# A third pair of residual buffers, and a new order of copies and splits in the drain of an attention and expert kernel

## The diff under test

There are three pairs of residual buffers in place of two. The third lies in space that was free and partly under the first-layer weights of expert 1. The load of a pair is issued one odd step (two steps) sooner, and the load of expert 1's rounded first-layer weights moves from step 57 to step B - 1. At step B ScalarE copies the last graph's probabilities and inverse sums before it normalises graph B - 3. VectorE, which split the attended values of the last two graphs into rounded and rest part, now splits those of the last three; ScalarE and GpSimd no longer do so for graph B - 3.

```diff
-        sb("free", [P, 2304], F32, s1)
+        xu = [sb("xu2", [P, 2, 2, D], F32, s1)]
+        sb("free", [P, 768], F32, s1)
...
-        xu = [sb(f"xu{p}", [P, 2, 2, D], F32, s1) for p in range(2)]
+        xu = [sb(f"xu{p}", [P, 2, 2, D], F32, s1) for p in range(2)] + xu
...
+        def third(n):
+            return (n // 2) % 3
+
+        def stored(p):
+
+            return (PAIRS - p + 2) // 3
...
             def load_residual(t):
-                sp.dma_start(xu[t % 2][:, :, 0, :], x[2 * t:2 * t + 2].rearrange("g n d -> n g d")).then_inc(xu_loaded[t % 2], 16)
+                sp.dma_start(xu[t % 3][:, :, 0, :], x[2 * t:2 * t + 2].rearrange("g n d -> n g d")).then_inc(xu_loaded[t % 3], 16)
...
-                if h % 2 == 1 and 2 <= t < PAIRS:
+                if h % 2 == 1 and 2 <= t + 1 < PAIRS:
                     for g in range(2):
-                        sp.wait_ge(xu_stored[t % 2][g], 16 * (t // 2))
-                    load_residual(t)
+                        reached(sp, xu_stored[(t + 1) % 3][g], 16 * ((t + 1) // 3))
+                    load_residual(t + 1)
...
-                if h == FIRST + 2 * PIECES + 4:
-                    load_w1_hi(1)
...
+            def load_under_residuals():
+
+                for g in range(2):
+                    act.wait_ge(xu_stored[2][g], 16 * stored(2))
+                act.wait_ge(ut_mm, B - 4)
+                load_w1_hi(1)
...
-                if 0 <= h - 2 < B - 2:
+                if 0 <= h - 2 < B - 3:
                     round_o(h - 2)
...
-                if has(h - 3):
+                if has(h - 3) and h != B:
                     normalise_x1(h - 3)
...
+                if h == B:
+                    take_inverse(h - 1)
+                    normalise_x1(h - 3)
                 if h == B - 1:
+                    load_under_residuals()
                     load_under_scores()
                     round_ut(0, 0, 0)
...
-                if has(h - 1):
+                if has(h - 1) and h != B:
                     take_inverse(h - 1)
...
-                if 0 <= h - 2 < B - 2:
+                if 0 <= h - 2 < B - 3:
                     rest_of_o(h - 2)
...
-                if n >= B - 2:
+                if n >= B - 3:
                     dve.wait_ge(ot_done, n + 1)
                     reached(dve, wo_mm, n - 1)
                     nc.vector.tensor_copy(flat(ot_hi[g][:]), flat(ot[g][:])).then_inc(ot_hi_done, 1)
```

More of the change, by code:

```diff
@@ L210, in gnn_moe_kernel @@
         x_loaded = [sem(f"x_loaded{p}") for p in range(2)]
-        xu_loaded = [sem(f"xu_loaded{p}") for p in range(2)]
+        xu_loaded = [sem(f"xu_loaded{p}") for p in range(3)]
         adj_loaded = [sem(f"adj_loaded{p}") for p in range(2)]
-        xu_stored = [[sem(f"xu_stored{p}{g}") for g in range(2)] for p in range(2)]
+        xu_stored = [[sem(f"xu_stored{p}{g}") for g in range(2)] for p in range(3)]
         ut_stored = [sem(f"ut_stored{g}") for g in range(2)]
@@ L409, in _ @@
                     reached(sp, u_done, n + 1)
-                    sp.dma_start(xu_dram[n], xu[slot(n)][:, n % 2]).then_inc(xu_stored[slot(n)][n % 2], 16)
+                    sp.dma_start(xu_dram[n], xu[third(n)][:, n % 2]).then_inc(xu_stored[third(n)][n % 2], 16)
                     if n < B - 1:
@@ L417, in _ @@
             for g in range(2):
-                for p in range(2):
-                    sp.wait_ge(xu_stored[p][g], 16 * (B // 4))
+                for p in range(3):
+                    sp.wait_ge(xu_stored[p][g], 16 * stored(p))
                 sp.wait_ge(ut_stored[g], 16 * (B // 2 - g))
@@ L585, in transpose_u @@
                 for c in range(DC):
-                    last = nc.tensor.transpose(bank[3][:, c * N:(c + 1) * N], xu[slot(n)][:, n % 2, 1, c * P:(c + 1) * P], ident[:])
+                    last = nc.tensor.transpose(bank[3][:, c * N:(c + 1) * N], xu[third(n)][:, n % 2, 1, c * P:(c + 1) * P], ident[:])
                 last.then_inc(ut_mm, 1)
@@ L764, in normalise_x1 @@
             def normalise_x1(n):
-                p, g = slot(n), n % 2
+                p, g = third(n), n % 2
                 reached(act, rs2_ready, n + 1)
@@ L930, in _ @@
                     for g in range(2):
-                        act.wait_ge(xu_stored[0][g], 16 * (B // 4))
+                        act.wait_ge(xu_stored[0][g], 16 * stored(0))
                     activate(0, 0, choice(0, 0))
-                if has(h - 3):
+                if has(h - 3) and h != B:
                     normalise_x1(h - 3)
@@ L1080, in add_output_bias @@
             def add_output_bias(n):
-                p, g = slot(n), n % 2
-                reached(pool, xu_loaded[p], 16 * (pair(n) // 2 + 1))
+                p, g = third(n), n % 2
+                reached(pool, xu_loaded[p], 16 * (pair(n) // 3 + 1))
                 nc.gpsimd.tensor_tensor(xu[p][:, g, 0, :], xu[p][:, g, 0, :], bo_wide[:], ALU.add).then_inc(xbo_done, 1)
             for h in STEPS:
-                if 0 <= h - 2 < B - 2:
+                if 0 <= h - 2 < B - 3:
                     rest_of_o(h - 2)
```

## The computation

```python
def gnn(x, adj, Wq, Wk, Wv, bv, Wo, bo):          # x: [64, 128, 384], already layer-normed
    q, k, v = x @ Wq.T, x @ Wk.T, x @ Wv.T + bv   # 12 heads of 32
    a = einsum('bnhd,bmhd->bhnm', q, k) * 384 ** -0.5 + adj[:, None]
    a = where(all(a == 0, axis=-1)[..., None], -inf, a)
    o = einsum('bhnm,bmhd->bnhd', nan_to_num(softmax(a)), v)
    return o @ Wo.T + bo

def ffn(x, router_w, router_b, w1, b1, w2, b2, ln_g, ln_b):   # x: layer-normed
    gate = softmax of the top 2 of (x.mean(axis=1) @ router_w.T + router_b)
    h = [gelu, silu, mish, gelu](einsum('bld,edh->belh', x, w1) + b1)
    y = einsum('be,beld->bld', gate, einsum('belh,ehd->beld', h, w2) + b2) + x
    return layernorm(y) * ln_g + ln_b

x = x + gnn(layernorm(x), adj)
x = x + ffn(layernorm(x))
```

## Baseline

| What | Value |
|---|---|
| time, median of 3 runs | 1637.24 us (1636.73 to 1639.28) |
| the profiled execution: its time, its span | 1636.18 us, 1633.9 us |
| TensorE matmul busy | 1587.6 us, 97% |
| VectorE, ScalarE, GpSimd busy | 1210.2 us, 970.6 us, 687.0 us |
| 200 to 400 us: matmul busy, granted clock | 200.00 us, 1.00 |
| 680 to 700 us: matmul busy, granted clock | 9.88 us, 0.83 |
| 700 to 720 us: matmul busy, granted clock | 14.22 us, 0.83 |
| 720 to 740 us: matmul busy, granted clock | 17.61 us, 1.00 |
| 740 to 800 us: matmul busy, granted clock | 57.37 us, 1.00 |

### One profiled run, no edit

One profiled execution on the slowest core, in us unless ns is written; L12 is line 12 of the kernel. 1 busy time (PEld: TensorE's weight loads), 2 busy tenths in 40 slices (PEclk: granted clock), 3 DMA queues, 4 the chain that ended last, 5 costly groups with the idle time before them and its releaser, 6 DMA issues.

```text
span 1633.9 us, 46196 instructions
## 1 busy us (share of the span) xinstructions
PE 1587.6 (97%) x12720; PEld 1523.8 (93%) x12721; DVE 1210.2 (74%) x3750; ACT 970.6 (59%) x2883; POOL 687.0 (42%) x1106
## 2 busy tenths in 40 slices
PE   7999999999999999779999999999999999999998
PEld 7999999999999999779999999999999999999997
DVE  5788878888788888657766666776777867677776
ACT  6899999989888888663433333443444434344442
POOL 4787888877787777541111111111111111111112
PEclk9999999999999999989999999999999999999999
DMA  6333333344444434662111122121211111211211
GB/s 198 137 116 121 124 111 113 124 149 163 162 147 155 154 123 143 229 258 94 45 59 60 60 60 60 59 60 60 60 59 47 55 60 60 60 59 56 64 45 45
DMA packets 93517, 163.94 MB, mean 100 GB/s; under 512 B 10304, under 2 KB 73792, under 8 KB 92096
## 3 DMA queue, kind: packets, MB, share of 16 engines
q1 hardware_dynamic: 91664, 145.01, 27.2%
q10 hardware_dynamic: 1584, 15.73, 2.6%
HBM read 96.22 MB, written 64.49 MB: 98 GB/s over the span
## 4 chain that ended last, share of the span: by engine, by line
PE 90%; DVE 3%; issue 2%; ACT 2%; DMA 1%; DVEq 1%; POOL 1%; ACTq 0%; POOLq 0%; SPq 0%
PE bank L480 69%; PE bank L554 5%; PE bank L689 5%; PE bank L507 3%; PE bank L577 3%; PE bank L594 2%; PE bank L586 1%; PE bank L563 1%; DMA xu_scratch<-xu 1%; DVE inverse L1413 1%; DVE half_t L1406 1%; DVE inverse L1409 1%; ACT at_hi L974 0%; DVEq L1290 0%; ACT inverse L981 0%
## 5 line engine op out<-in xcount | busy, mean ns | idle before, releaser
L480 PE MATMUL bank<-w_hi,ut_in 128*128 x1536 | 421.7, 342 | 0.4
L480 PE MATMUL bank<-w_both,at_hi 128*128 x1524 | 388.7, 335 | 8.9 <-DVE at_lo L1378 8.9
L761 ACT ACTIVATE prob<-att,heads 128x128 f32<-128x128 f32 x768 | 297.8, 398 | 12.6 <-DVE heads L1142 10.7
L480 PEld LDWEIGHTS bank<-w_both,at_hi 128*128 128x128 f32 x1524 | 274.4, 188 | 13.7 <-issue 13.7
L480 PEld LDWEIGHTS bank<-w_hi,ut_in 128*128 128x128 f32 x1536 | 280.0, 188 | 1.1 <-issue 1.1
L480 PE MATMUL bank<-w_lo,ut_in 128*128 x768 | 257.1, 335 | 0.0
L480 PE MATMUL bank<-w_both,at_lo 128*128 x762 | 255.0, 335 | 0.0
L974 ACT ACTIVATE at_hi<-bank,gate_col 128x384 fp32r<-128x384 f32 x254 | 133.8, 578 | 198.6 <-PE bank L689 196.6
L900 ACT ACTIVATE hid<-hid 128x384 f32<-128x384 f32 x192 | 95.0, 527 | 254.2 <-DVE hid L1299 252.5
L1299 DVE TENSOR_TENSOR hid<-bank,b_wide 128x384 f32<-128x384 f32 x256 | 130.7, 552 | 119.3 <-PE bank L480 112.7
L1378 DVE SCALAR_TENSOR_TENSOR at_lo<-bank,gate_col,at_hi 128x384 fp32r<-128x384 f32 x254 | 144.7, 611 | 95.6 <-ACT at_hi L974 95.3
(11 more groups left out here) (140 smaller groups left out, 3507.5 us busy)
## 6 DMA issues: line engine op xcount, KB each, us to landing
xu_scratch<-xu SPq DMA_DIRECT2D x64, 384.0 KB, 2.3
xz<-xu_scratch SPq DMA_DIRECT2D x64, 384.0 KB, 3.2
x_in<-in_x SPq DMA_DIRECT2D x32, 384.0 KB, 3.4
xu<-in_x SPq DMA_DIRECT2D x32, 384.0 KB, 4.2
ut_scratch<-ut_out SPq DMA_DIRECT2D x64, 192.0 KB, 1.9
ut_in<-ut_scratch SPq DMA_DIRECT2D x64, 192.0 KB, 2.4
out_dram<-xz SPq DMA_DIRECT2D x64, 192.0 KB, 1.9
w_lo<-in_L_ffn_w SPq DMA_DIRECT2D x4, 1152.0 KB, 6.1
```

The source lines that it names most:

```text
L480: last = nc.tensor.matmul(acc, lhs[c][a], rhs[c][b], start=start and n == 0, stop=stop and n == len(terms) - 1)
L761: nc.scalar.activation(prob[g][:, hh, :], att[g][:, head, :], ACT.Exp, bias=neg_max[g][:, head:head + 1], scale=-1.0, accum_out=row_sum[g] ...
```

## Timing with the edit

About level: a run takes 0.46% less time than it did.

| What | Before | After |
|---|---|---|
| time, median of 5 runs each | 1637.40 us (1636.73 to 1639.28) | 1629.78 us (1629.32 to 1633.20) |
| ratio after / before, 95% interval | | 0.9954 (0.9942 to 0.9965) |
| the profiled execution: its time, its span | 1636.18 us, 1633.9 us | 1629.46 us, 1627.5 us |
| 680 to 700 us: matmul busy, granted clock | 9.88 us, 0.83 | 12.89 us, 0.99 |
| 700 to 720 us: matmul busy, granted clock | 14.22 us, 0.83 | 17.74 us, 0.93 |

The account below looks back on a forecast made before the run. The drain's chain, through GpSimd's residual wait and then graph 61's store, was taken to bound the gain: 7.4 + 0.6 - 0.9 - 3.0 = 4.1 us, so 1633.1 us. Predicted 1633.0 us, 8 times in 10 within 1629.0 to 1636.3.

Parts of the forecast that it names:

- Where the change acts: Attention stage: no gain, TensorE busy all 200 us of 200 to 400 us; only the drain, about 680 to 740 us, can gain.
- The wait for the residual load: Drain: GpSimd's 7.45 us wait for the last pair but one's load goes, as it is issued at an idle time; 7.4 us off.
- TensorE's clock: Drain: TensorE no longer falls to the lower clock (mean 0.83 there); about 0.6 us more gained.
- The split on VectorE delays the last exponentials: Drain: graph 61's split on VectorE delays its next maxima, hence ScalarE's last exponentials; 0.9 us lost.
- The copies of the last probabilities: Drain: copying them first removes about 1 us of TensorE's 2.76 us wait, but the chain does not run there.
- The moved weight load queues ahead of graph 61's store: Drain: 1152 KB of first-layer weights go ahead of the store, at about 400 GB/s; 3.0 us lost.
- The rival of the prediction: Drain: transfers do not start sooner with the rest, so 3.0 us and 0.9 us come undiluted, 1641 us; slower given 0.05.
- The other case that it named: Drain: graph 61's store does not queue behind the added weights; gain 7 us or more, no separate chance given.

## Afterwards

### Why the prediction was right, and where its sum was too small

The change made the kernel 7.6 us faster (1637.40 to 1629.78 us); 4 us were forecast. The main cause is one wait of the queue that issues the transfers. With two pairs of residual buffers the load of the last pair but one (pair 30) needed the buffer of pair 28, and waited 8.3 us until the store of that pair's last rows had landed; the store was caught in a burst of weight loads. So the residual load left at 678.32 us, into the next burst, and GpSimd, with the rest of the drain behind it, waited 7.45 us for it. With three pairs of buffers, each load at its old step and the old order of copies and splits the kernel took 1628.73 us (ratio to the kernel before 0.9958, interval 0.9944 to 0.9972). With this one wait added to it, it took 1636.20 us (ratio 0.9994, interval 0.9975 to 1.0012).

- **Where the change acts.** The prediction said that the attention stage before the drain gains nothing, since TensorE is busy for all of 200 to 400 us. It is so after as well (200.00 us of 200), and the gain arises between 680 and 720 us.
- **The wait for the residual load, 7.4 us.** The size was right: GpSimd's step starts 6.48 us sooner in an execution that came to the drain 1.01 us later, together 7.5 us. The prediction laid it to a load issued two steps sooner, at an idle time, and that is how it went in the full change: the load left at 649.91 us and landed in 3.4 us. But the sooner step is not needed. With three pairs and each load at its old step the kernel took 1628.73 us, no slower than the full change; there the load left at 670.27 us, into the first burst, and was in time all the same. What both have in common is the buffer, by which the load no longer waits for a store that was just issued. The prediction did not name that wait.
- **TensorE's clock, 0.6 us.** Graph 59's normalised rows come 6.45 us sooner and graph 60's 6.83 us, so 0.4 us came from TensorE and what feeds it between them. The granted clock of 680 to 700 us rose from 0.83 to 0.99, and that of 700 to 720 us from 0.83 to 0.93. How much of the 0.4 us is the clock's was not separated.
- **The split on VectorE delays the last exponentials, 0.9 us.** From graph 60's rows (6.83 us sooner) to graph 61's (714.44 to 708.42 us, 6.02 us sooner) 0.8 us are lost, close to the forecast. The traces of the other kernels bear it out: the rows of graph 61 come 9.3 to 9.6 us after those of graph 60 in the three kernels with the new order, and 8.6 us after them in three of the four with the old one. The fourth, with the old wait put back, has 9.6 us too, so the order is not all that can lengthen this stretch.
- **The copies of the last probabilities, 1 us off TensorE's wait, but not on the chain.** The wait went from 2.76 to 1.67 us, and the last output projection ended 8.0 us sooner (723.6 to 715.6 us). The time did not follow, as forecast: with the new order undone and the rest kept the kernel took 1630.01 us, and with the new order alone, without the third pair, 1638.94 us (ratio to before 1.0009, interval 0.9994 to 1.0023).
- **The moved weight load queues ahead of graph 61's store, 3.0 us.** This term of the sum was wrong. The store was in flight for 8.19 us against 9.07 us before. With the moved load left out altogether the store took 8.69 us, and the kernel 1630.85 us, no faster than with it. The prediction took 1152 KB at 400 GB/s as time that the store must stand in line. By the trace they were not in line ahead of it at all: the moved load went out at 697.51 us, 4.0 us ahead of the next load, partly into slices of 30 and 160 GB/s, and had landed at 703.1 us, 6 us before the store left. The most it could do was to push back the loads behind it. Besides, the loads leave from ScalarE's queue and the store from SyncE's. The Trainium skill, "DMA: Bandwidth & Descriptors", section "Queues, rings and completion order", says that each DMA engine goes round between the queues that have work for it, a packet from each in turn. By that rule a longer row of loads in one queue holds back what stands behind it there, but not a store in the other. The two flights, 8.19 and 8.69 us, fit this rule, but they fit the early landing as well. No run separates the two reasons.

The terms as measured: 7.5 + 0.4 - 0.8 + 0.9 (the store's shorter flight) = 8.0 us at the store's landing, counted from the drain's start. The sum fell short by its last term, forecast as a loss of 3.0 us. The profiled pair lost some of that again in the expert stage. After a wait of TensorE of 2.38 us (before: 2.19 us) its granted clock was lower there, which the first row of the group after the wait and the stretches around it show (stretch, length, busy time of TensorE's matmuls and weight loads, VectorE, ScalarE and GpSimd, granted clock PEclk, DMA share, GB/s). Before:

```profile
764.77 0.61 PE L480 MATMUL bank<-w_both,at_hi 128*128 x2 [2.19 <-DVE at_lo L1378]
...
764.00:770.00 6.00, 5.23 (x32) 5.21 (x33) 4.46 (x10) 2.12 (x5) 1.22 (x2) 1.00 0.01 3
```

After:

```profile
757.22 0.73 PE L488 MATMUL bank<-w_both,at_hi 128*128 x2 [2.38 <-DVE at_lo L1395]
...
758.00:761.00 3.00, 3.00 (x11) 3.00 (x11) 2.37 (x7) 0.99 (x2) 1.01 (x2) 0.50 0.00 0
...
756.00:763.00 7.00, 5.78 (x26) 5.75 (x27) 4.37 (x10) 1.09 (x3) 1.22 (x2) 0.76 0.01 1
```

From 758 to 761 us the clock was at its lower level, 1.2 GHz (0.50). The same 18 matmuls took 3.4 us on the chain before and 5.0 us after. The start of that group was 7.55 us sooner, its end 5.97 us, and the spans differ by 6.4 us. Nothing shows this to be a part of the change: in the traces of the five other kernels TensorE waits for 2.12 to 2.50 us at this place, and the granted clock of 740 to 780 us is 1.00 in each of them. How often it falls over many executions was not tried; the medians differ by 7.6 us.

The rival of the prediction, slower at 1641 us if the transfers of the drain did not start sooner with the rest, did not come about: they did. The load that opened the last burst before, at 707.61 us, left at 701.55 us, with the moved one ahead of it. The other case that it named, 7 us or more if the store does not queue behind the added weights, is what happened. The measured time lies only 0.8 us inside the fast end of the range, so the range held although this term was off by its whole size.

### What to carry to other kernels

A late load is first read from the queue that issues it: if that queue waited for a store of the same buffer, another buffer can take the wait away, and the load need not move in the program. In this kernel the wait for the store then stayed (8.6 us) or went, but nothing that was needed soon stood behind it. A store that takes 2.3 us here as a median took 10.7 us when a burst of weight loads met it, and the load that reuses its buffer at once inherited that delay. Before added bytes are charged to a later transfer, look at when they go out: here 1152 KB landed 6 us before the store left and cost nothing that shows.

### What was not expected of the hardware

- The 384 KB store of graph 61's rows was in flight for 8.19 us with the 1152 KB load in the drain and for 8.69 us without it, with the DMA engines moving about 410 GB/s in both. Over the whole kernel the median of such stores is 2.3 us.
- A pause of TensorE of 2.38 us was followed by matmuls at a lower granted clock (a mean of 0.76 over the stretch from 756 to 763 us, and 0.50, the lower level of 1.2 GHz, from 758 to 761 us), which cost 1.6 us. At the same place in six other kernels pauses of 2.12 to 2.50 us were followed by the full clock, so the length of the pause alone does not tell which it will be.
